# Last round of a four-batch audio tower: third group of heads ahead of the third batch's experts, the last batch's expert tensors apart

## The diff under test

It moves group 2 of batch 3 ahead of the experts of batch 2 in both lane lists, replaces the string of turns as a whole, gives the last batch (u = 1) tensors of its own for the expert steps, laid over the stage space of slot 0, and lets h1 hold both the residual and the output (before, the output was written to xin). The batch's own waits change with it.

```diff
 for _b in range(1, B):
-    GROUPS += [(_b, "A", 0), (_b, "A", 1)] + [(_b - 1, "F", e) for e in range(E)] + [(_b, "A", 2)]
+    _f = [(_b - 1, "F", e) for e in range(E)]
+    GROUPS += [(_b, "A", 0), (_b, "A", 1)] + (_f + [(_b, "A", 2)] if _b < B - 1 else [(_b, "A", 2)] + _f)
...
 ORDER = merged("""
-m22 n3 m3 n14 m3 n4 m n4 m4 n m18 n m4 n3 m n m15 n5 m n3 m7 s14 m t2 s6 e3 s b e s e s e s2 e2 s2 v e s e v t2
...
-e s2 v2 e v t e s5 v e v e s2 v2 t e2 s v2 e t v e v2 e t e v2 e3 v e5 v e2 v e2 v e v e o v2 o v o3 v4 f4 v f25
-o f3 s7 f t s2 f s4 t e2 s v e t v s e s f s2 v e v e t2 v2 e f t f4 e f v2 e v e v e v e v2 e2 v2 e v e v e v e
-v3 o6
+m7 n2 m16 n3 m n4 m n8 m4 n8 m5 n m21 n4 m7 n m13 n3 m4 n6 s9 b s5 m2 t2 s5 m s e s e s e s e s3 e v e2 s e2 s e
...
+v s2 e v s e s2 v2 s3 v t e2 v2 s2 v2 t f4 v2 e v e v e f2 v t f e f4 t f v2 f e2 v t v e v e f3 v2 e f e v e f3
+v e f5 v2 e f v e v e v e v f14 s7 v s t2 f s4 v s4 e2 v2 s2 t e v e f s v e t v e v o2 f t v e2 f3 v2 e v e t v e
+v e v2 e2 v2 e v e v e v e v2 o v o9
 """)
...
+        hn2_1, nT2_1, f0_1, ff_1, v2_1, gt_1, gm_1, z_1, zs_1 = over([("hn2", [P, NT, D], F32), ...], 0)
+        hn2, nT2, f0, ff, v2 = (ynf, hn2_1), (yT, nT2_1), (f0_0, f0_1), (ff_0, ff_1), (v2_0, v2_1)
+        gt, gm, z, zs, h1 = (gt_0, gt_1), (gm_0, gm_1), (z_0, z_1), (zs_0, zs_1), (h1_0, xin)
...
-                        if b >= 3:
-                            sp.wait_ge(*stored.at(b - 2, 0))
                         sp.dma_start(source[b][:, :, :], one(x, b).rearrange("o (n p) d -> p (o n) d", p=P)
...
-                        if what == "ot" and b:
+                        if what == "ot" and 0 < b < B - 1:
                             act.wait_ge(*filled_at(b - 1, F_END))
+                        elif what == "ot" and b:
+                            act.wait_ge(*filled_at(b - 1, VG_END))
+                        elif b == B - 2:
+                            act.wait_ge(*filled_at(b + 1, A_END))
...
                     elif what == "p":
                         if n == 0:
                             dve.wait_ge(*h0b_ok.at(b, 1))
                             if b == 0:
                                 dve.wait_ge(*filled_at(1, ("M", "xt", NK - 1)))
+                            elif b < B - 1:
+                                dve.wait_ge(*stored.at(b, 0))
                             else:
-                                dve.wait_ge(*emptied_at(b - 1, F_END))
-                        ins = nc.vector.tensor_tensor(h1[:, n:n + 4:3, :], pair(b, key, D), h0b[:, n:n + 4:3, :],
+                                dve.wait_ge(*filled_at(b, ("M", "xt", NK - 1)))
+                        ins = nc.vector.tensor_tensor(h1[u][:, n:n + 4:3, :], pair(b, key, D), h0b[:, n:n + 4:3, :],
                                                       ALU.add)
...
                     elif what == "no":
                         if n == 0:
...
+                            if b == B - 1:
+                                for k in range(NQ):
+                                    dve.wait_ge(*stack_w[k].at(b, 96))
+                                dve.wait_ge(*h0b_ok.at(b, 1))
+                                dve.wait_ge(*filled_at(b, M_END))
+                                nc.vector.memset(v2[u][:, :, :, HD:HD + 1], 1.0)
+                            elif b:
                                 dve.wait_ge(*filled_at(b - 1, ("F", "o2", NK - 1)))
...
                     elif what == "p2":
                         if n == 0:
                             dve.wait_ge(*h1b_ok.at(b, 1))
-                            if b + 2 < B:
-                                dve.wait_ge(*filled_at(b + 2, ("M", "xt", NK - 1)))
-                            else:
-                                dve.wait_ge(*stored.at(b, 0))
-                        ins = nc.vector.tensor_tensor(xin[:, n:n + 4:3, :], pair(b, key, D), h1[:, n:n + 4:3, :],
+                        ins = nc.vector.tensor_tensor(h1[u][:, n:n + 4:3, :], pair(b, key, D), h1[u][:, n:n + 4:3, :],
                                                       ALU.add)
```

More of the change, by code:

```diff
@@ L137, in maxima_groups @@
     for b in range(1, B):
-        out += [(b, "M", 0), (b, "A", 1)] + [(b - 1, "F", e) for e in range(E)] + [(b, "A", 2)]
+        f = [(b - 1, "F", e) for e in range(E)]
+        out += [(b, "M", 0), (b, "A", 1)] + (f + [(b, "A", 2)] if b < B - 1 else [(b, "A", 2)] + f)
     return out + [(B - 1, "F", e) for e in range(E)]
@@ new lines @@
+t2 m3 s3 e s e s e n s e s2 e s2 e2 s3 v m e2 s e v t2 m2 e2 v e v e m6 v e2 v n3 e2 v n e v2 s3 v f v2 e3 f4 v
+e f2 m s e v e2 f2 s m f3 s2 m2 s v e f s2 m3 v b f e s f7 m f m3 f2 s2 f4 m2 f3 s m2 f2 t2 v s4 v m s2 m v f3 t
+s2 e s4 m e2 m6 s e m3 e2 m e m6 v e2 n e v e s e m3 v s e v e m t s f v2 m s2 f m f m t m2 v l t m6 e f e s m4
+s3 v e s2 v e t2 v e s v e s2 v2 s e2 f v2 s2 v m e2 s2 v e v e t s3 v2 e2 m v s2 v e m s v e s2 v e t s v2 e2 s
+v s m e3 v e2 v e3 m e v e2 v e s v e s2 v2 o2 m v t2 o4 v s2 v s2 v2 f e2 f4 m e v f2 e2 f2 m b e m f3 e s2 f3
@@ new lines @@
+n3 f4 s3 v e3 f4 s2 f s v e2 f4 v s2 f n e t v e f3 s4 v s2 n t2 s2 e4 v n3 t n2 e n s e3 n2 v n2 s v e2 n4 v e2
+v e n5 v e f4 n f4 s n5 s n f t n s v e s4 n v s n l s3 n2 t n5 v n2 s n2 e v e s2 v e n v e n v e s3 n2 v2 e n
+e v s v2 n t2 e2 n3 s2 v n2 s2 n2 e t2 v e n2 v e v e n7 v2 e v n e v e v e v e v n2 e v e3 n e n e n2 v e3 v e2
+v e v e s4 n2 v2 n s n s o s3 o s3 n s2 o2 t s2 v o t s2 v s o e v e2 s v s e v s e s e s2 v s2 e v e3 s v e2 b
+t v e v e v2 t e2 v e5 v e3 v e2 f12 v2 e2 f2 l f10 v s14 f2 t f8 t e f2 v s3 e s e2 s v e2 v e3 s e v t s e2 s
@@ L270, in checked @@
         follows(b, ("F", "g3"), b, ("F", "yt", 0))
-        follows(b, ("F", "yt", 2), b + 1, ("F", "g1"))
-        follows(b, ("F", "pv", 2, NT - 1), b + 1, ("F", "vg", 0))
-        follows(b, ("F", "s2", 2, NT - 1, 0), b + 1, ("F", "fq", 0))
+        if b + 1 < B - 1:
+            follows(b, ("F", "yt", 2), b + 1, ("F", "g1"))
+            follows(b, ("F", "pv", 2, NT - 1), b + 1, ("F", "vg", 0))
         follows(b, ("F", "o2", 1), b + 1, ("F", "yt", 0))
@@ L379, in audio_tower @@
         h0b = sb("h0b", [P, NT, D])
-        h1 = sb("h1", [P, NT, D])
-        source = (xin, h1, xin, xin)
+        h1_0 = sb("h1", [P, NT, D])
+        source = (xin, h1_0, xin, xin)
         qs = sb("qs", [STACK + MPARTS, 2, HG, TP], BF16)
@@ L394, in audio_tower @@
         yT = sb("yT", [128, T + HALF])
[L395 to L400, removed]
+        v2_0 = sb("v2", [P, NT, E, HD + 1])
+        gt_0 = sb("gt", [P, 2, NT, GH])
+        f0_0 = sb("f0", [HD, T + 2])
+        ff_0 = sb("ff", [128, 2, T])
+        z_0 = sb("z", [P, 12, NT, E])
+        zs_0 = sb("zs", [P, 8, NT])
         ynf = sb("ynf", [P, NT, D])
[L402 to L405, removed]
+        gm_0 = ynf[:, :, :].rearrange("p t d -> p (t d)")[:, 0:E * NT * GH].rearrange("p (e t g) -> p e t g", e=E, t=NT)
         mf = sb("mf", [P, 2, MF])
@@ L429, in audio_tower @@
                                      ("parts", [128, 2, 3, T], BF16), ("h0", [P, NT, D], F32)])
+        hn2_1, nT2_1, f0_1, ff_1, v2_1, gt_1, gm_1, z_1, zs_1 = over(
+            [("hn2", [P, NT, D], F32), ("nT2", [128, T + HALF], F32), ("f0", [HD, T + 2], F32), ("ff", [128, 2, T], F32),
+             ("v2", [P, NT, E, HD + 1], F32), ("gt", [P, 2, NT, GH], F32), ("gm", [P, E, NT, GH], F32),
+             ("z", [P, 12, NT, E], F32), ("zs", [P, 8, NT], F32)], 0)
+        hn2, nT2, f0, ff, v2 = (ynf, hn2_1), (yT, nT2_1), (f0_0, f0_1), (ff_0, ff_1), (v2_0, v2_1)
+        gt, gm, z, zs, h1 = (gt_0, gt_1), (gm_0, gm_1), (z_0, z_1), (zs_0, zs_1), (h1_0, xin)
         stackd = nc.dram_tensor("stackd", [B, 2 * NK, len(QPARTS), KH, T], BF16, kind="Internal").ap()
@@ L521, in run @@
                     st, what = key[:2]
-                    r = SPACE[b]
+                    r, u = SPACE[b], int(b == B - 1)
                     if key == ("M", "x"):
@@ L701, in scores, with times_values @@
                 return mm
-            def times_values(st, g, i):
+            def times_values(b, st, g, i):
+                u = int(b == B - 1)
                 for s, e in cuts(P * i, T):
@@ L709, in times_values @@
                         else:
[L710 removed]
+                            w, m0, m1 = v2[u][:, i, g, :], 0, HD + 1
                         mm = nc.tensor.matmul(acc[m0:m1, C0 + s:C0 + e], w, pt[:, i % 2, h, s:e],
@@ L814, in run @@
                         pe.wait_ge(*normed[2].at(b, NPAIR))
-                        mm = turn(b, key, hn2)
+                        mm = turn(b, key, hn2[u])
                     elif what == "fq":
                         pe.wait_ge(*emptied_at(b, ("F", "n2", NK - 1)))
-                        mm = features_of(b, key, O_FQK + 128 * n, nT2)
+                        mm = features_of(b, key, O_FQK + 128 * n, nT2[u])
                     elif what == "vg":
-                        mm = tokens_of(b, key, nT2, O_VG, D + GH)
```

(44 more changed lines are left out.)

58 lines of the change are left out of this document (25 added, 33 removed).

## What the kernel has to compute

```python
def reference(x, ...):                                   # x: [4, 750, 192]
    h = _L0_tok_ref(x, ...)                              # mixer: x@W_in, 4-tap conv, silu,
                                                         #   silu(h@W_x) * silu(h@W_z) @ W_out, normalise
    h = h + _L0_attn_ref(_layernorm(h), ...)             # 12 heads of 16, causal softmax attention
    h = h + _L0_ffn_ref(_layernorm(h), ...)              # 3 experts of 64, each a causal attention
    return h

def _L0_ffn_ref(x, Wqk, bqk, Wv, bv, conv_w, conv_b, glob, pos_bias, Wg1, bg1, Wg2, bg2, Wp, bp):
    gate = softmax(relu(x @ Wg1 + bg1) @ Wg2 + bg2)      # per token, 3 values
    top_w, top_i = top_k(gate, 2); top_w = softmax(top_w)
    qk = x @ Wqk + bqk                                   # q, k of 3 experts
    for e in range(3):
        ...                                              # expert 0: q through a 3-tap conv
        att = masked_softmax(q_e @ k_e.T * scale)
        ys.append(att @ (x @ Wv[e] + bv[e]))
    return (stack(ys) * w_e).reshape(Bx, Tx, Cx) @ Wp + bp
```

## Where the time went without the edit

| | before |
|---|---|
| median of 3 runs (lowest to highest) | 772.33 us (771.04 to 772.95) |
| profiled execution, its time | 768.74 us |
| profiled execution, its span | 766.8 us |
| PE busy | 687.0 us (90%) |
| DVE busy | 484.3 us (63%) |
| ACT busy | 307.3 us (40%) |
| POOL busy | 104.4 us (14%) |
| granted clock of TensorE, mean | 0.96 |

### Profiler output for the unedited kernel

How to read it: one execution, slowest core, us unless ns; L and a number is a source line. 1 busy time by engine, 2 the same in 40 slices (tenths; PEclk the granted TensorE clock), 3 DMA queues, 4 the chain that set the end, 5 groups by cost and what they waited for, 6 DMA issues and landing times.

```text
span 766.8 us, 11595 instructions
## 1 busy us (share of the span) xinstructions
PE 687.0 (90%) x4536; PEld 419.3 (55%) x4536; DVE 484.3 (63%) x1070; ACT 307.3 (40%) x442; POOL 104.4 (14%) x153
## 2 busy tenths in 40 slices
PE   4799977998899999999999999999998999964994
PEld 2357463544365566565664567656654576542663
DVE  0985649649967488677468846883968565135631
ACT  1332310561364625434357722336157543615140
POOL 3014230200006015000040021300040000020000
PEclk9999998899999999999999999999999999977995
DMA  5400272027040000631320002017200120010001
GB/s 155 122 0 1 59 176 69 19 75 182 2 123 1 1 1 4 170 73 36 89 62 2 1 1 47 17 42 202 62 2 3 31 62 3 2 31 0 2 1 30
DMA packets 30243, 37.56 MB, mean 49 GB/s; under 512 B 4877, under 2 KB 29657, under 8 KB 30062
## 3 DMA queue, kind: packets, MB, share of 16 engines
q1 hardware_dynamic: 30190, 36.83, 18.7%
HBM read 20.48 MB, written 16.34 MB: 48 GB/s over the span
## 4 chain that ended last, share of the span: by engine, by line
PE 71%; DVE 16%; ACT 7%; issue 3%; POOL 1%; DMA 1%; DVEq 0%; ACTq 0%
PE acc L711 14%; PE ps L619 11%; PE ps L696 6%; PE ps L639 6%; PE ps L652 5%; DVE m L1150 5%; PE ps L674 4%; PE ps L643 3%; PE ps L656 3%; PE ps L630 3%; DVE m L1146 3%; PE ps L666 3%; PE ps L699 2%; PE ps L692 2%; PE ps L605 2%
## 5 line engine op out<-in xcount | busy, mean ns | idle before, releaser
L900 ACT ACTIVATE pt<-ps 125x750 f32<-125x750 f32 (+4 forms) x168 | 103.8, 657 | 161.2 <-PE ps L693 71.1
L674 PE MATMUL ps<-ks,qs 96*128 96x500 bf16 (+3 forms) x384 | 88.3, 318 | 14.6 <-DVE m L1146 5.2
L696 PE MATMUL ps<-qs,ks 98*128 98x250 bf16 (+3 forms) x384 | 88.5, 310 | 6.8 <-DVE m L1150 1.7
L619 PE MATMUL ps<-cv,W 128*128 128x375 f32 x288 | 92.7, 480 | 0.0
L1146 DVE TENSOR_REDUCE m<-ps 125x1 f32<-125x625 f32 (+1 forms) x96 | 78.4, 865 | 21.9 <-PE ps L676 21.7
L1150 DVE TENSOR_REDUCE m<-ps 125x4 f32<-125x500 f32 (+2 forms) x72 | 70.2, 1021 | 13.0 <-PE ps L676 12.5
L699 PE MATMUL ps<-mask_k,idb 125*128 125x125 bf16 x360 | 74.7, 223 | 0.0
L904 ACT ACTIVATE pt<-ps 125x1000 f32<-125x1000 f32 (+1 forms) x72 | 60.0, 867 | 35.4 <-PE ps L699 35.3
L619 PEld LDWEIGHTS ps<-cv,W 128*128 128x128 f32 x288 | 53.8, 189 | 36.5 <-issue 2.2
L711 PE MATMUL acc<-pt,vaug 125*32 125x250 f32 (+3 forms) x960 | 67.6, 395 | 0.9 <-ACT pt L904 0.7
L711 PE MATMUL acc<-pt,v 125*65 125x250 f32 (+3 forms) x240 | 64.3, 386 | 0.4 <-ACT pt L900 0.2
(11 more groups left out here) (183 smaller groups left out, 1123.2 us busy)
## 6 DMA issues: line engine op xcount, KB each, us to landing
stackd<-parts SPq DMA_DIRECT2D x16, 281.2 KB, 3.8
qs<-stackd SPq DMA_DIRECT2D x8, 562.5 KB, 4.8
ks<-stackd SPq DMA_DIRECT2D x8, 562.5 KB, 6.5
stackd<-parts SPq DMA_DIRECT2D x8, 421.9 KB, 3.6
stackd<-parts SPq DMA_DIRECT2D x16, 140.6 KB, 3.7
qs<-stackd SPq DMA_DIRECT2D x8, 281.2 KB, 3.6
ks<-stackd SPq DMA_DIRECT2D x8, 281.2 KB, 5.0
out_dram<-xin SPq DMA_DIRECT2D x4, 468.8 KB
```

Of the source, the lines that this page charges most:

```text
L619: mm = nc.tensor.matmul(d[0:m, C1 + s:C1 + s + HALF], w[k], src[k][:, s:s + HALF], start=(k == 0), stop=(k == n - 1))
L674: nc.tensor.matmul(d[0:WL, c + s:c + e], qs[0:STACK, SLOT[g], h + k, P * i:P * i + WL], ks[0:STACK, SLOT[g], h + k, s:e], start=True, stop ...
L696: mm = nc.tensor.matmul(d[0:WL, c + s:c + e], ks[:, SLOT[g], h + k, P * i:P * i + WL], qs[:, SLOT[g], h + k, s:e], start=True, stop=not diag)
L900: ins = nc.scalar.activation(pt[:, i % 2, h, a0:T], ring(b, key)[0:P, C0 + a0:C0 + T], ACT.Exp, scale=HD ** -0.5 if st == "F" else DH ** -0.5)
```

## Expected

TensorE, busy for 90% of the span, was taken as the bound except at the end; 772.3 less 15 us (21 - 6) gave 757, and with a few us either way for the new merge 758 us, range 749 to 768.

## Measured

The kernel now needs 4.4% less time.

| | before | after |
|---|---|---|
| median | 772.64 us | 738.29 us |
| lowest to highest | 771.04 to 774.68 us | 735.83 to 740.92 us |
| profiled execution, its time | 768.74 us | 740.34 us |
| profiled execution, its span | 766.8 us | 738.6 us |
| TensorE busy / idle in the span | 687.0 / 79.8 us | 678.4 / 60.2 us |

The ratio after to before is 0.9559, 95% interval 0.9534 to 0.9584: 34 us less. The two profiled executions differ by 28.4 us, so the traces account for most of it; that of before (768.74 us) is faster than any of its four timed ones.

The account below looks back on a forecast made before the run.

Parts of the forecast that it names:

- the last round: Batch 3's third head group ahead of batch 2's experts, its preparation among them: saves about 21 - 6 = 15 us.
- The step that failed: All rounds before the last: their order is merged anew, worth a few us either way; likeliest time put at 758 us.
- the 40 us that the forecast priced: From 670 to 710 us, batch 3's expert preparation with nothing beside it: TensorE idle for 16.8 us.
- 21 us of idle time and slow clock: Batch 3's expert preparation: 16.8 us idle plus about 4.5 us of slowness, which other work could fill.
- 6 us that stay idle: Behind batch 2's last scores: some 8 us of chain, against which TensorE holds only a projection and two value steps.
- the part named: Behind batch 2's last scores: projection 2, two splits of three 0.83 us copies, two VectorE chains; some 8 us.
- the 4.5 us of slowness: TensorE's busy time at low granted clock (0.56 and 0.58) around batch 3's preparation, about 4.5 us that could be filled.
- The way to no gain: First additions of batches 1 and 2 wait for stores: 15 us back, 773 us; within 0.3% 0.06, slower 0.07.

## Looking back

### Why the prediction was too small

The kernel went from 772.6 to 738.3 us; the forecast was 758 us with a range of 749 to 768. The main cause of the measured outcome is the new merge of the steps ahead of the last round: with nothing but the first 895 of 1232 steps put in the new order, lanes, tensors and last round as before, the kernel took 752.7 us, 19.8 us less. The traces of the two differ by 16.5 us, and 16.4 us of that are gained by the start of batch 2's second scores, at 368.0 us; up to there TensorE is idle for 11.9 us less. The last round, on top of it, gives the other 14.4 us (752.7 to 738.3).

- **The step that failed** is the sentence that "the order of all earlier rounds is merged anew, worth a few us either way". It measured 19.8 us in one direction. The forecast looked for the change where its words put it, in the last round, and read the windows there; it gave the part of the diff that replaces the whole order string no term of its own. The profile before had the rows: TensorE was idle for 17.6 us in the first 100 us of the span and 12.8 us in the second, with a clock of 0.91 there, and 79.8 us in all, of which the 40 us that the forecast priced hold only 16.8. (Not all of it can be had by an order: 9.4 us are TensorE's wait for the first input.)
- **Where the merge found it.** With only the first 209 steps in the new order the kernel took 763.9 us, 8.7 us less. Between 100 and 160 us TensorE's idle time fell from 7.6 to 5.6 us. One stretch of 16 steps, where output projections of batch 1 had stood right behind the gate that GpSimd computes for them, gave 5 us (interval 2.9 to 7.3) when other projections were put between; TensorE's wait there fell from 3.8 to 1.1 us, which by itself is less than the 5 us. The remaining 11 us come from steps 210 to 895. Up to batch 2's second scores TensorE was idle for 29.3 us before, 24.2 us with the first 209 steps new and 17.4 us with the first 895; which of the many short waits went by which move was not taken apart, nor why the busy time up to there is some 4 us shorter. In these three traces it is not the clock, which was low for 61.8, 62.1 and 61.7 us. In the timed executions the clock has a part: its mean was 0.949 to 0.953 before and 0.957 to 0.960 with the first 895 steps new, and the medians differ by 3 us more than the traces.
- **The last round was right in its mechanism; that its size came out so close is in part luck.** Forecast were 15 us, from 21 us of idle time and slow clock less 6 us that stay idle. Measured are 14.4 us. Of 16.8 us idle in the last batch's expert preparation 5.4 us are left, and what remains is the part named: two splits of three 0.83 us copies and VectorE's subtractions behind the last scores of batch 2. The overlap is what pays: with the new order of groups and the own tensors, but the preparation held back behind batch 2's experts, the kernel took 761.8 us, 23.5 us more than after. That is some 9 us more than with the old last round behind the same new order of the first 895 steps (752.7 us): moving the third group of heads ahead does not pay by itself. (The two also differ in the waits for stores, worth some 3 to 5 us, so the 9 us are not the move's alone.)
- **Terms that the forecast did not name** lie inside those 14.4 us and nearly cancel. In the place that it priced, 11.4 us of idle time came back, but of the 4.5 us of slowness less than 2: TensorE is busy at the low clock for 10.8 us in the 40 us of before and still for 7.4 us in those of after. Another stretch got worse, the preparation of batch 2's experts (before 566.7 to 592.4 us, after 576.0 to 613.1 us, now with steps of batch 3's third group among it): TensorE is idle for 6.1 us in it instead of 3.4, and its clock is low for 17.1 us instead of 3.4. From 600 to 620 us of after the granted clock is 0.69. Which of the new neighbours is to blame was not tested. Against that, some 2 us of waits are gone between batch 2's expert scores and the end of batch 3's heads and 2.3 us between batch 3's expert scores and its output, and the last projections gain 3.4 us (below).
- **The way to no gain** was that additions wait for stores to land. It is there: a store takes 7.1 us to land (forecast: up to 7.7 us), but VectorE waited only 5.4 us for two of them and not 15, having other work in the meantime. With the output of two batches written elsewhere, the kernel took 735.0 us, 3.3 us less than after, a difference within the two intervals; in the traces the stretches around the two stores are 4.8 us shorter. Under the old order of the first 895 steps the same waits were 7.4 us long, and the stretch with the first of them took 5.3 us more than without it, instead of 2.1 us. That is the likeliest reason for some 3 of the 5 us by which the two halves measured apart (19.8 and 9.6 us) give less than the 34 us of the whole; the rest is within the spread of the executions.

The clock also paid at the very end. These are the last output projections on the chain of before, and then of after (start, duration, engine, output, line):

```profile
750.58 1.61 PE ps L652 x4
752.20 0.94 PE ps L656 x4
```

```profile
725.23 0.89 PE ps L658 x4
726.11 0.52 PE ps L662 x4
```

In before they ran at a granted 0.50 (1.2 GHz), behind a stretch in which TensorE waited for the turned results, and all three took 7.6 us (750.58 to 758.20). In after two output projections of batch 2 stand in that stretch, the clock stayed at 1.00 (2.4 GHz), and the three took 4.2 us (725.23 to 729.42). This comes with the last round: from the start of the first to that of the third they take 5.0 us in before and with only the first 895 steps in the new order, and 2.7 us in after and with only the last round changed. The Trainium skill, page "TensorE: Matmul & The Clock Gate", section "Terms", puts the penalty of the low clock at the time spent in it times one half; the 3.4 us lost of 7.6 us are close to that.

### What to carry to other kernels

When a diff replaces a whole schedule, the schedule is a change of its own: list the idle time and the low clock of every stage before, not only where the diff's new feature sits, and give the merge a term and a range by what lies there (here some 30 us in the first 200, of which 9.4 us are the wait for the first input and cannot be reordered away). To part a schedule from a feature, splice the orders: a prefix of one with the rest of the other shows in one run what each is worth, and the start of the same step in both traces shows where the lead arises and whether it is given back. Check in the traces that two kernels agree up to the first step that differs: here two stood 4.2 us apart at a step up to which their lists are the same, and a difference of whole spans would have put that down to the edit. Moving an independent block earlier paid here only with the dependent chain behind it spread among other work; with the chain left bare the kernel took 761.8 us, against 752.7 us with the block where it had been.

### What was not expected of the hardware

The price of a bare dependent stretch is not its idle time alone. In the kernel with the preparation held back, TensorE's idle time rose by 12.7 us against after from the first step that differs, and its busy time by 8.4 us, for the same matmuls, with a granted clock of 0.50 to 0.85 from 670 to 720 us.

The same steps in the same order are not granted the same clock in each execution. Of thirteen executions of before timed together the fastest took 768.6 us at a mean clock of 0.960 and the slowest 774.8 us at 0.949. In two traces whose TensorE does the same up to batch 2's second scores, before and the kernel with only the last round changed, it is idle for 29.3 and 28.4 us up to there; the clock is low for 20.5 us in one and for 37.5 us in the other, and the second takes 4.3 us longer.
